# Graph attention on one core: 64 rows of every fiftieth gather fetched by SyncE, one transfer per row

### What does this kernel compute?

```python
h = jnp.maximum(_layernorm(x, axis=-1), 0.0)
h = (h @ W_node.T).reshape(num_nodes, H, HD)
e = (edge_features @ W_edge.T).reshape(num_edges, H, HD)
h_src = h[src]
h_tgt = h[tgt]
att = jnp.sum(jnp.concatenate([h_src, h_tgt, e], axis=-1) * a, axis=-1)
att = jnp.where(att > 0, att, 0.2 * att)
m = jnp.maximum(segment_max(att, tgt), 0.0)
ex = jnp.exp(att - m[tgt])
denom = segment_sum(ex, tgt) + (num_edges - deg)[:, None] * jnp.exp(-m)
h_prime = segment_sum((ex / denom[tgt])[:, :, None] * h_src, tgt)
out = x + h_prime.reshape(num_nodes, H * HD)
```

### Which lines change?

In every odd chunk POOL's gather of the last slot (25 of 25) covers partitions 0 to 63. SP fetches the rows of partitions 64 to 127: it loads the 64 indices into one partition (`own_i`), then, for each, loads the index into a register, with bounds, and starts a transfer of one table row to one partition. The first 32 follow the loads of the odd chunk, the other 32 the loads of the next even chunk. VectorE waits for both halves before it uses the rows.

```diff
+OWN = 64
...
+        own_i = sb("own_i", [1, OWN], I32)
...
+        own_ids_in, own_in, sp_past = sem("own_ids_in"), pair("own_in"), sem("sp_past")
...
+            def load_own_ids(t):
+                with nc.allow_non_contiguous_dma("one index of each run"):
+                    sp.dma_start(own_i[:, :], src[P - OWN:P, bass.ds(t * CHUNK + CHUNK - 1, 1)].rearrange("p o -> o p")).then_inc(own_ids_in, 16)
+
+            def fetch_own(half, before):
+                sp.wait_ge(own_ids_in, 16 * (before + 1))
+                sp.sem_inc(sp_past, 1)
+                for i in range(half * OWN // 2, (half + 1) * OWN // 2):
+                    row = sp.value_load(own_i[0:1, i:i + 1], min_val=0, max_val=N - 1)
+                    sp.dma_start(rows[P - OWN + i:P - OWN + i + 1, 1, CHUNK - 1, :], table[bass.ds(row, 1), :]).then_inc(own_in[half], 16)
+
+            def load_and_fetch(t, b, before):
+                load_chunk(t, b, before)
+                if b == 1:
+                    fetch_own(0, before)
+                else:
+                    if not (isinstance(t, int) and t == 0):
+                        fetch_own(1, before - 1)
+                    if not (isinstance(t, int) and t == T - 1):
+                        load_own_ids(t + 1)
+
+            pairwise(sp, T, load_and_fetch, store_running, lag=2, after=2)
-            pairwise(sp, T, load_chunk, store_running, lag=2)
...
-                    gather(rows[:, b, c, :], table, src_c[:, b, c:c + 1]).then_inc(rows_in[b], 16)
+                    hi = P - OWN if b == 1 and c == CHUNK - 1 else P
+                    gather(rows[0:hi, b, c, :], table, src_c[0:hi, b, c:c + 1]).then_inc(rows_in[b], 16)
...
                 else:
                     dve.wait_ge(rows_in[src_b], 16 * CHUNK * (came + 1))
+                if src_b == 1:
+                    for half in range(2):
+                        dve.wait_ge(own_in[half], 16 * OWN // 2 * (came + 1))
```

### Where does the old version spend its time?

The page is one execution under the profiler, slowest core; times in us unless marked ns, Lnnn a source line. Parts: engine busy times, 40 slices in busy tenths (PEclk is TensorE's granted clock), DMA queues, the critical chain, the costliest instruction groups (busy, mean ns, idle before and its releaser), DMA issues.

```text
span 4374.6 us, 20909 instructions
## 1 busy us (share of the span) xinstructions
PE 800.0 (18%) x4044; PEld 779.0 (18%) x4044; DVE 2343.9 (54%) x2990; ACT 1345.6 (31%) x969; POOL 3266.4 (75%) x3434
## 2 busy tenths in 40 slices
PE   4301212121212121212121212121212121212110
PEld 4201212121212121212121212121212121212110
DVE  7205555555555555555555555555555555555553
ACT  5402333333333333333333333333333333333330
POOL 6677777777777777777777777777777777777757
PEclk7555555555555555555555555555555555555555
DMA  8703444444444444444444444444444444444444
GB/s 260 242 2 109 152 127 152 127 152 128 151 128 151 128 152 127 152 127 152 127 152 127 152 127 152 128 152 127 152 128 151 128 151 128 151 128 150 128 140 141
DMA packets 225886, 616.65 MB, mean 141 GB/s; under 512 B 117056, under 2 KB 129856, under 8 KB 209232
## 3 DMA queue, kind: packets, MB, share of 16 engines
q1 hardware_dynamic: 98864, 359.93, 22.6%
q0 software_dynamic: 114240, 249.95, 21.3%
q10 hardware_dynamic: 12768, 6.62, 0.7%
HBM read 378.66 MB, written 237.57 MB: 141 GB/s over the span
## 4 chain that ended last, share of the span: by engine, by line
POOL 66%; issue 25%; DMA 4%; ACT 2%; DVE 2%; POOLq 0%; PE 0%; SPq 0%; ACTq 0%; DVEq 0%
POOL rows L381 62%; POOL dump L381 2%; POOL seeds L384 2%; DMA src_c<-in_src 1%; ACT dump L614 1%; DMA dump<-in_dst,piece_i 1%; DMA rows<-table,src_c 1%; ACT signs L541 1%; DMA dump<-running,last_idx 0%; DVE banks L864 0%; DVE past L651 0%; DVE sums L793 0%; DMA table<-tab 0%; POOLq L250 0%; PE banks L486 0%
## 5 line engine op out<-in xcount | busy, mean ns | idle before, releaser
L381 POOL DMA_INDIRECT rows<-table,src_c x3125 | 2955.4, 946 | 960.5 <-issue 946.2
L520 PE MATMUL banks<-wscore,feat_c 128*128 128x8 f32 x3250 | 714.4, 362 | 3314.6 <-DVE banks L864 3281.9
L520 PEld LDWEIGHTS banks<-wscore,feat_c 128*128 128x128 f32 x3250 | 702.7, 332 | 3326.4 <-DVE banks L864 3128.2
L793 DVE TENSOR_TENSOR_SCAN sums<-fade_w,banks 128x3432 f32<-128x3432 f32 (+1 forms) x126 | 913.4, 7249 | 4.3
L838 DVE TENSOR_TENSOR att<-att,rows 128x100 f32<-128x100 f32 (+1 forms) x126 | 43.5, 345 | 1595.9 <-DMA rows<-table,src_c 1595.9
L598 ACT ACTIVATE expd<-expo 128x100 f32<-128x100 f32 (+1 forms) x126 | 36.0, 286 | 2600.4 <-DVE expo L853 2600.4
L614 ACT ACTIVATE dump<-sums 128x3300 f32<-128x3300 f32 (+1 forms) x126 | 773.9, 6142 | 0.3 <-DVE sums L793 0.3
L864 DVE TENSOR_TENSOR banks<-rows,banks 128x3300 f32<-128x3300 f32 (+1 forms) x126 | 765.0, 6071 | 0.0
L606 ACT ACTIVATE fade_w<-fade 128x3432 f32<-128x3432 f32 (+1 forms) x126 | 383.4, 3043 | 83.4 <-DVE fade L860 83.4
L381 POOL DMA_INDIRECT dump<-running,last_idx x98 | 99.5, 1015 | 31.7 <-issue 28.4
L384 POOL DMA_INDIRECT seeds<-seed_val,seed_idx x98 | 94.9, 969 | 29.9 <-issue 29.9
(11 more groups left out here) (131 smaller groups left out, 766.9 us busy)
## 6 DMA issues: line engine op xcount, KB each, us to landing
running<-dump SPq DMA_DIRECT2D x124, 1700.0 KB, 6.5
feat_c<-in_feats SPq DMA_DIRECT2D x125, 832.0 KB, 8.1
rows<-table,src_c POOLq DMA_INDIRECT x3125, 2.5
rows<-in_x SPq DMA_DIRECT2D x21, 448.0 KB, 4.0
table<-tab ACTq DMA_DIRECT2D x14, 462.0 KB, 7.3
out<-fade_w SPq DMA_DIRECT2D x14, 448.0 KB, 4.6
seeds<-blank SPq DMA_DIRECT2D x5, 1250.0 KB, 8.0
seed_c<-seeds SPq DMA_DIRECT2D x125, 50.0 KB, 6.9
```

The source lines that it names most:

```text
L381: return pool.indirect_dma_start(to, None, rows_of, bass.IndirectOffsetOnAxis(ap=idx, axis=0))
L520: last = pe.matmul(banks[:, 7, SCORES + i * 2 * H:SCORES + (i + 1) * 2 * H], feat_c[:, b, i, :], wscore[:, :, :].rearrange("p a h -> p (a ...
L793: return dve.tensor_tensor_scan(dst_ap, factors, plus, 0.0, ALU.mult, combine)
```

### How fast was the old version?

| What | Value |
|---|---|
| Time before, median of 3 runs | 4372.34 us (4371.7 to 4374.97) |
| The profiled execution's own time, and its span | 4376.61 us, 4374.6 us |
| POOL busy | 3266.4 us (75%) |
| VectorE busy | 2343.9 us (54%) |
| ScalarE busy | 1345.6 us (31%) |
| TensorE matmul busy | 800.0 us (18%) |
| Chain that ended last | POOL 66%, issue 25%, DMA 4% |
| Gather of `rows`, issue to landing, median | 2.5 us |

### What was predicted before the run?

POOL paces at 62.6 us per two chunks, but a wait loop through SP's 64 fetches, 21.2 + 64c us with c = 0.74, takes 68.6: 6.0 over, 62 times, +370 us, hence 4740 us, range 4345 to 5800.

### Did it help?

The edit cost 66.2% of the run time.

| What | Before | After |
|---|---|---|
| Time, median | 4373.66 us (4371.7 to 4375.68, 4 runs) | 7268.28 us (7261.28 to 7272.58, 4 runs) |
| Ratio, with its 95% interval | | 1.6617 [1.6588, 1.6646] |
| Span of the profiled execution | 4374.6 us | 7259.4 us |
| POOL busy | 3266.4 us | 3259.1 us |
| Instructions in the trace | 20909 | 45185 |

What follows compares the result with a forecast made beforehand.

Steps and rivals of the forecast that it cites:

- a loop of waits through SP's fetches, VectorE and the next load: SP's loads wait for VectorE, which needs 64 fetches: 21.2 + 64c us per two chunks, over POOL's 62.6 above c = 0.65.
- one fetch costs 0.34 us for the transfer and 0.40 for load, check and address, 0.74 in all: On SP, each row fetch was estimated at 0.74 us, making the loop 68.6 us, 6.0 over, 62 times: +370 us.
- The bound it leaned on: On SP, register work of a loop turn, 0.60 us, taken as a nearest bound because no row showed a register load.
- the loop closes through VectorE's terms: SP may load chunk t+2 only after VectorE's terms of chunk t, which need both fetch halves; VectorE's part 9.6 us.
- the shortened gather gives back up to 0.47 us: On POOL, 62 shortened gathers give back 62 x 0.47 = 29 us if busy time is proportional, nothing if fixed.
- the way to a faster kernel that the prediction held open: Fetches under 0.65 us hide in SP's idle time; POOL keeps 0.2 to 0.4 us per shortened gather: about 4355 us.
- The chance of 0.30 for faster: For the whole kernel, the probability given to a time faster by over 0.2% was 0.30.

### Why was the prediction wrong?

The prediction had the direction and the mechanism, and missed the size of one term, the cost of a fetch: it said 4740 us, up to 5800, and the kernel took 7268.

**The main cause.** SP needs 1.29 us for each row that it fetches, 64 rows in two chunks are 82 us, and POOL needs only 62.6 us for its 50 gathers. SP also loads the indices that POOL's next gathers need, so POOL stood idle 2900 us for them. With SP's fetches sent to a tile that nobody reads, so that no engine waits for them, SP's turn of two chunks still took 95.8 us and the kernel 6416.8: SP's occupancy alone is 2042 of the 2894 us. With the register loads, their checks and the address work taken out and all transfers left in, it took 4374.35 us against 4374.49 before (ratio 0.9998 [0.9989, 1.0008]).

**Step: a loop of waits through SP's fetches, VectorE and the next load would be longer than POOL's two chunks above 0.65 us per fetch.** Right in kind. Its parts in the trace of the change, in the order of one turn: 2.3 us of loads, 41.0 for the first 32 fetches, 4.8 for a store and four loads, 41.3 for the other 32, 1.0 from the end of the last issue to its landing, 12.4 on VectorE and ScalarE, 0.8 for the store, 5.5 at the loop turn: 109.1 us. Without the fetches that is 26.8, and without the 5.2 us stop 21.6 us, where the prediction had 21.2. That these two agree is in part luck: the loads took 6.5 us and not 8.2, the landing 1.0 and not 2.5, but VectorE and ScalarE took 12.4 and not 9.6. With the 26.8 us the loop passes 62.6 at (62.6 - 26.8) / 64 = 0.56 us per fetch. With 32 rows in place of 64 the kernel took 4547.6 us, only 173 us more than before: the loss starts past a threshold, and is not proportional to the rows.

**Step: one fetch costs 0.34 us for the transfer and 0.40 for load, check and address, 0.74 in all.** This failed; it is the mis-sized term. A fetch took 1.29 us. The transfer was not the miss, with 0.28 us. What was put at 0.40 took 1.01: the load 0.49, its check 0.17, the address 0.08, and the gaps between the instructions the rest. 64 x (1.29 - 0.74) = 35 us of the 40.5 us by which the loop was longer than the predicted 68.6. With 1.29 in it, the prediction's own sum gives 4372 + 62 x (21.2 + 82.6 - 62.6) = 6924 us. The bound it leaned on was a loop turn's register work, 0.60 us, which holds no load from memory, so it was no bound for one; and the upper end of its range, 5800 us, is about its sum at 1.0 us per fetch.

**The estimate would have fallen short even with both parts measured alone.** With 64 loads and checks but no transfers the kernel took 4377.2 us and a row cost 0.56 us; with transfers at fixed rows and no loads a row cost 0.30 us. Their sum, 0.86 us, is a third less than the 1.29 of both in turn. A register load behind a transfer's issue takes 0.49 us, behind another load's check 0.27, and the address instructions exist only where a loaded value meets a transfer. With eight loads, then eight transfers, the kernel took 6318.0 us, 950 us less, with most loads at 0.27. Why the load is slower behind a transfer was not settled. Without the bounds check it took 6146.7 us, 1120 us less. The Trainium skill, Runtime: NRT & Kernel Launch, section on instruction fetch mechanics, gives about 200 ns per register for a TENSOR_LOAD from HBM, "(uncached AXI)", where loads are round trips. This case's loads read on-chip memory, not HBM: 0.27 us is of that order, 0.49 us is over double.

**Step: the loop closes through VectorE's terms.** Partly right. The loop does close through VectorE, but by way of ScalarE and a store. The store of the even chunk before comes ahead of the next load in SP's program. It waits for a dump that ScalarE does behind the late chunk's exponentials, so 12.4 us passed where the prediction had 9.6 for VectorE; the landing was 1.0 us and not 2.5. With SP's fetches kept but nobody waiting for the rows, the kernel took 6416.8 us, so this wait and what hangs on it are the other 29% of the loss.

**Not in the prediction: the loop turn.** With the long body SP stood still 5.2 us at each of about 60 turns, 310 us in all. The net cost is less: the four loads behind the stop went out in 2.1 us, and in 3.9 us at the one place where SP did the same work without it, so a turn was 3.3 us longer, an estimated 200 us or 7% of the loss. The instruction queue moved 373 packets against 10 before. With 256 or more per-row instructions in the body the stop was there, with 192 or fewer it was not, also not with 64 row transfers at fixed addresses. Each stop came right behind a store of 1.7 MB, and whether the store sets its length was not tested. The Trainium skill, Runtime: NRT & Kernel Launch, section on instruction fetch mechanics, says that a taken branch whose target is outside the two-page window "forces a DMA fetch of the target page before execution can continue"; the trace shows the stop and the packets that go with it, but not that the one waits for the other.

**Step: the shortened gather gives back up to 0.47 us.** It gave 0.04 us (0.90 against 0.94), 62 times 2.5 us. So the way to a faster kernel that the prediction held open, about 4355 us with every fetch hidden, was not there: even at a fetch cost of zero the change could give 0.06%, and the kernel with transfers at fixed rows and the short gather took 4374.35 us against 4374.49, no difference. The chance of 0.30 for faster rested on a proportional cost that no row bore out.

### What carries over to other kernels?

Moving rows from one indirect gather to per-row transfers trades 0.04 us on POOL for 64 x 1.29 us on SP; before moving part of an instruction, ask what its time depends on, for here it hardly depends on the rows. An engine that only issues transfers has a budget: add what one turn issues, register loads and address work included, and compare it with the bottleneck's turn, since its loads feed the bottleneck. Where rows must be fetched by loaded addresses, load several registers first, leave out checks that aren't needed, and keep the loop body short. Neither of the first two made this change pay: with either alone the kernel was still over 40% slower than before, and both together were not run.

### What did the runs show of the hardware?

- A register load from SBUF took 0.27 us on SP after another load's check and 0.49 to 0.53 us after a transfer's issue.
- A single-row transfer at a fixed address cost SP 0.30 us each in a row of 32.
- An indirect gather of 64 rows kept POOL busy 0.90 us, one of 128 rows 0.94 us.
- A loop on SP with 256 or 384 per-row instructions stopped 5.2 us at each turn, with 192 it did not. Four loads went out in 2.1 us behind such a stop, and in 3.9 us without one.
